# Score products on the whole array, with attention in even entries and projections of a head pair in odd ones

### Which function is being tuned?

```python
def _L1_gnn_ref(seq_inputs, Wq, bq, Wk, bk, Wv, bv, Wf, bf, graph_mask):   # x [16, 512, 384], adj [16, 512, 512]
    q = _heads(seq_inputs @ Wq + bq)                  # [16, 6, 512, 64]
    k = _heads(seq_inputs @ Wk + bk)
    v = _heads(seq_inputs @ Wv + bv)
    scores = jnp.einsum('bhqd,bhkd->bhqk', q, k) / np.sqrt(HEAD_SIZE)
    bias = jnp.where(graph_mask, 0.0, NEG)[:, None]
    probs = jax.nn.softmax(scores + bias, axis=-1)
    ctx = jnp.einsum('bhqk,bhkd->bhqd', probs, v)
    ctx = ctx.transpose(0, 2, 1, 3).reshape(seq_inputs.shape[0], seq_inputs.shape[1], H)
    return ctx @ Wf + bf
h = jnp.maximum(_layernorm(x, axis=-1), 0.0)
x = x + _L0_gnn_ref(h, adj, ...)
h = jnp.maximum(_layernorm(x, axis=-1), 0.0)
x = x + _L1_gnn_ref(h, ..., adj)
```

### Which lines change?

- Scores: for each head three tiles of 128 partitions. `q_both` holds the high part of q on the head's own half and its low part on the other half, `k_twice` the high part of k on both halves, `k_rest` the low part of k on the own half and zeros on the other. Two whole-array products a head replace three half-array ones. Each tile has two slots, used in turn by the head pairs.
- The high and low parts of q and k are written by two instructions of 64 partitions each instead of one of 128. The second half of `k_twice` is filled by a DMA from the first, issued by ScalarE (`double_keys`).
- Order on TensorE: `attend` runs in even entries only, for two entries together and ahead of `turn_prob`; the q and k projections of a head pair run together in entries 1, 5 and 9. The value and output projections and the normalisation move to other entries. For the first graph two of four q and k projections leave the graph stage.
- On ScalarE and VectorE the copies of projections come at the head of the entry after the one in which the product is made; on ScalarE the exponentials come ahead of the copy of transposed probabilities.
- GpSimd's first two gathers of a slot come ahead of its reciprocal root.

```diff
@@ LayerEnd.__init__ @@
-        self.s_hi = [self.at(f"a_s_hi{i}", [P, APAIRS, N], F32R, 8 * weight + i * part) for i in range(2)]
-        self.s_lo0 = self.at("a_s_lo0", [P, APAIRS, N], F32R, 8 * weight + 2 * part)
...
-        self.s_lo1 = behind("a_s_lo1", [P, APAIRS, N], F32R, 2 * part)
+
+        piece = 4 * N
+        inside = [self.at(f"a_half{i}", [P, N], F32R, 8 * weight + i * piece) for i in range(9)]
+        outside = [behind(f"a_half{9 + i}", [P, N], F32R, 2 * part + i * piece) for i in range(3)]
+
+        self.q_both = [inside[0:2], inside[4:6]]
+        self.k_twice = [inside[2:4], [inside[8], outside[0]]]
+        self.k_rest = [inside[6:8], outside[1:3]]
+        self.rest_clear = sem("rest_clear")
+        self.twice_in = [Steps(sem(f"twice_in{g}"), 32) for g in range(APAIRS)]
...
@@ helpers @@
+HALF = (slice(0, P // 2), slice(P // 2, P))
+
+
+def score_slot(b, g):
+    return (b.parity + g) % 2
+
+
+def split_hi(act, le, f, n, bank):
+
+    g, i = n // 2, n % 2
+    out = (le.q_both, le.k_twice)[i][score_slot(f, g)]
+    for a in range(2):
+        own = HALF[a]
+        act.activation(out[a][own, :], bank[own, :], ACT.Identity, bias=le.b_cols[own, i, g:g + 1]
+                       ).then_inc(le.qk_hi.sem, 1)
+
+
+def split_lo(dve, le, f, n, bank):
+
+    g, i = n // 2, n % 2
+    hi = (le.q_both, le.k_twice)[i][score_slot(f, g)]
+    lo = (le.q_both, le.k_rest)[i][score_slot(f, g)]
+    for a in range(2):
+        own, to = HALF[a], HALF[1 - a if i == 0 else a]
+        dve.wait_ge(le.qk_hi.sem, le.qk_hi.done(f, 2 * n + a + 1))
+        dve.scalar_tensor_tensor(out=lo[a][to, :], in0=bank[own, :], scalar=le.b_cols[own, i, g:g + 1],
+                                 in1=hi[a][own, :], op0=ALU.add, op1=ALU.subtract).then_inc(le.qk_lo.sem, 1)
+
+
+def double_keys(act, le, f, g):
+
+    act.wait_ge(le.qk_hi.sem, le.qk_hi.done(f, 4 * g + 4))
+    act.sem_inc(le.alone_act, 1)
+    for a in range(2):
+        tile = le.k_twice[score_slot(f, g)][a]
+        act.dma_start(tile[HALF[1 - a], :].bitcast(F32), tile[HALF[a], :].bitcast(F32)).then_inc(le.twice_in[g].sem, 16)
+
+
+def clear_rest(pool, le):
+    for slot in le.k_rest:
+        for a in range(2):
+            pool.memset(slot[a][HALF[1 - a], :].bitcast(F32), 0.0).then_inc(le.rest_clear, 1)
+    pool.wait_ge(le.rest_clear, 4)
...
@@ graph_phase, scalar @@
-                if at == LAST and pr >= 2:
+                if at == LAST and pr in (2, 3):
                     first_qk_hi(act, le, pr - 2)
+                if (at, pr) == (LAST, 4):
+                    double_keys(act, le, FIRST, 0)
...
@@ dense_phase @@
-        V_AT = (0, 1, 2, 3)
-        LAST_QK_AT = (4, 5)
+        V_AT = {2: (0,), 3: (1, 2), 4: (3,)}
+        OWN_QK_AT = {1: (2, 3), 5: (4, 5)}
+        NEXT_QK_AT = {9: (0, 1)}
         TRANSPOSE_AT = {6: (0, 1), 7: (2,)}
-        QK_AT = (8, 9, 10, 11)
-        PROJECT_AT = (6, 7, 8, 10)
-        NORM_AT = 2
+        PROJECT_AT = {7: 0, 8: 1, 10: 2, 11: 3}
+        RESIDUAL_AT = {8: 0, 9: 1}
+        LAST_RESIDUAL_AT = {10: 2, 11: 3}
+        OWN_DOUBLE_AT = {2: 1, 6: 2}
+        NEXT_DOUBLE_AT = {10: 0}
+        STATS_AT = {0: (0, 1), 2: (2, 3)}
+        SHIFT_AT = 3
+        NORM_AT = {4: (0, 1), 5: (2, 3)}
         SHARE_AT = {1: (0, 1), 2: (2, 3)}
-        EXP_AT = (2, 3, 4, 5)
-        ELU_AT = (3, 4, 5, 6)
+        EXP_AT = (2, 3, 5, 6)
+        ELU_AT = (3, 4, 6, 7)
...
@@ dense_phase, scalar @@
+            def fronts(att, f, e):
+
+                if att is not None:
+                    for n in OWN_QK_AT.get(e, ()):
+                        front_qk(att, n)
+                    for t in V_AT.get(e, ()):
+                        values(att, t)
+                if f is not None:
+                    for k in TRANSPOSE_AT.get(e, ()):
+                        front_transposed(f, k)
+                    for n in NEXT_QK_AT.get(e, ()):
+                        front_qk(f, n)
+
             def slot(att, f, tail, pre):
                 for e in range(E):
+                    fronts(att, f, e - 1)
+                    if att is not None:
+                        exponentials(att, e, 0)
+                        exponentials(att, e, 1)
                     turned = entry_at(att, tail, e, NT)
                     if turned is not None:
                         evacuate(*turned)
+                    if att is not None and e in OWN_DOUBLE_AT:
+                        double_keys(act, le, att, OWN_DOUBLE_AT[e])
+                    if f is not None and e in NEXT_DOUBLE_AT:
+                        double_keys(act, le, f, NEXT_DOUBLE_AT[e])
                     pair = pair_at(att, tail, e, 5)
                     if pair is not None:
                         context_hi(*pair)
-                    if att is not None:
-                        exponentials(att, e, 0)
-                        exponentials(att, e, 1)
...
@@ dense_phase, tensor: scores @@
-                    pe.wait_ge(qk_hi.sem, qk_hi.done(b, 2 * g + 2))
-                    pe.wait_ge(qk_lo.sem, qk_lo.done(b, 2 * g + 2))
-                pe.wait_ge(max_done.sem, max_done.done(b, 2 * e))
+                    pe.wait_ge(qk_hi.sem, qk_hi.done(b, 4 * g + 4))
+                    pe.wait_ge(qk_lo.sem, qk_lo.done(b, 4 * g + 4))
+                    pe.wait_ge(le.twice_in[g].sem, le.twice_in[g].done(b, 32))
                 cols = slice(t * P, (t + 1) * P)
-                for i, (q, k) in enumerate(((s_hi[0], s_hi[1]), (s_hi[0], s_lo[1]), (s_lo[0], s_hi[1]))):
-                    for a in range(2):
-                        rows = slice(64 * a, 64 * a + AE)
-                        mm = pe.matmul(ps_s[a][:, :], q[rows, g, cols], k[rows, g, :], start=i == 0, stop=i == 2)
-                        if i == 2:
-                            mm.then_inc(score_ready.sem, 1)
+                at = score_slot(b, g)
+                for a in range(2):
+                    pe.wait_ge(max_done.sem, max_done.done(b, 2 * e + a - 1))
+                    q = le.q_both[at][a][:, cols]
+                    pe.matmul(ps_s[a][:, :], q, le.k_twice[at][a][:, :], start=True, stop=False)
+                    pe.matmul(ps_s[a][:, :], q, le.k_rest[at][a][:, :], start=False, stop=True
+                              ).then_inc(score_ready.sem, 1)
...
@@ dense_phase, tensor: slot @@
-                    for step, lag in ((turn_prob, NT), (attend, NT + 1)):
-                        entry = entry_at(att, tail, e, lag)
-                        if entry is not None:
-                            step(*entry)
-                    if att is not None and e in V_AT:
-                        values(att, V_AT.index(e))
-                    if att is not None and e in LAST_QK_AT:
-                        front_qk(att, 2 * (APAIRS - 1) + LAST_QK_AT.index(e))
+                    if e % 2 == 0:
+                        for lag in (NT + 2, NT + 1):
+                            entry = entry_at(att, tail, e, lag)
+                            if entry is not None:
+                                attend(*entry)
+                    entry = entry_at(att, tail, e, NT)
+                    if entry is not None:
+                        turn_prob(*entry)
+                    if att is not None:
+                        for t in V_AT.get(e, ()):
+                            values(att, t)
+                        for n in OWN_QK_AT.get(e, ()):
+                            front_qk(att, n)
                     if f is not None:
                         for k in TRANSPOSE_AT.get(e, ()):
                             front_transpose(f, k)
-                        if e in QK_AT:
-                            front_qk(f, QK_AT.index(e))
-                    if tail is not None:
-                        for t in projected_at(e):
-                            project(tail, t)
+                        for n in NEXT_QK_AT.get(e, ()):
+                            front_qk(f, n)
+                    if tail is not None and e in PROJECT_AT:
+                        project(tail, PROJECT_AT[e])
...
@@ dense_phase, vector @@
             def front_qk(f, n):
-                g, i = n // 2, n % 2
-                dve.wait_ge(score_ready.sem, score_ready.done(f, 8 * (g + 1) - 2 * E))
-                dve.wait_ge(qk_hi.sem, qk_hi.done(f, n + 1))
-                dve.scalar_tensor_tensor(out=s_lo[i][:, g], in0=bank("qk", n)[:, :],
-                                         scalar=b_cols[:, i, g:g + 1], in1=s_hi[i][:, g],
-                                         op0=ALU.add, op1=ALU.subtract).then_inc(qk_lo.sem, 1)
+                dve.wait_ge(score_ready.sem, score_ready.done(f, 8 * (n // 2 - 1)))
+                split_lo(dve, le, f, n, bank("qk", n))
...
+                    if tail is not None and e in RESIDUAL_AT:
+                        residual(tail, RESIDUAL_AT[e])
+                    fronts(att, f, e - 1)
...
```

(76 more changed lines are left out.)

### What does the profiler show before the change?

One profiled execution on the slowest core, in us unless ns is written; L12 is line 12 of the kernel. 1 busy time (PEld: TensorE's weight loads), 2 busy tenths in 40 slices (PEclk: granted clock), 3 DMA queues, 4 the chain that ended last, 5 costly groups with the idle time before them and its releaser, 6 DMA issues.

```text
span 1932.3 us, 30372 instructions
## 1 busy us (share of the span) xinstructions
PE 1827.4 (95%) x9744; PEld 1123.6 (58%) x9744; DVE 1440.5 (75%) x2877; ACT 1034.0 (54%) x2392; POOL 542.7 (28%) x474
## 2 busy tenths in 40 slices
PE   4999999999999999888999999999999999999996
PEld 3555555555555555445666666666666666666664
DVE  3888899998899999755767676776667666767652
ACT  4455555444455545326665666566656655665552
POOL 0000011111111011024543554365336534653000
PEclk9999999999999999988999999999999999999997
DMA  3333533334453343423134133312422342232011
GB/s 90 138 133 135 189 136 135 134 137 154 138 208 138 138 154 116 153 86 115 44 120 136 46 108 136 116 65 104 141 87 87 110 140 67 99 120 83 22 40 60
DMA packets 103152, 220.23 MB, mean 114 GB/s; under 512 B 10114, under 2 KB 72084, under 8 KB 102996
## 3 DMA queue, kind: packets, MB, share of 16 engines
q1 hardware_dynamic: 93396, 205.31, 30.7%
q10 hardware_dynamic: 9600, 12.99, 1.9%
HBM read 154.32 MB, written 63.95 MB: 113 GB/s over the span
## 4 chain that ended last, share of the span: by engine, by line
PE 34%; issue 7%; ACT 6%; DVE 5%; DMA 3%; ACTq 1%; DVEq 0%; POOL 0%; SPq 0%
PE a_ps_f L1543 12%; PE a_ps_p L1596 7%; PE a_ps_o L1609 6%; PE a_ps_s L1585 6%; PE a_ps_m L1543 3%; ACT a_prob L1489 2%; DVE a_raw L325 2%; ACT a_h L307 2%; DMA a_rdn_all<-rdn_rows_scratch 1%; DVE a_prob L1675 1%; DMA rdn_rows_scratch<-a_rdnT 1%; ACTq L1465 1%; ACT a_s_hi L1453 1%; ACT a_guest L294 1%; DVE a_res L1713 0%
## 5 line engine op out<-in xcount | busy, mean ns | idle before, releaser
L1175 DVE SCALAR_TENSOR_TENSOR g_prob<-g_g_all,g_qb,g_adjT 128x512 f32<-128x512 f32 x768 | 539.9, 774 | 61.0 <-PE g_ps_o L1046 59.9
L1046 PE MATMUL g_ps_o<-g_prob,g_h 128*33 128x512 f32 x1536 | 377.5, 599 | 9.2 <-DVE g_prob L1175 9.2
L1489 ACT ACTIVATE a_prob<-a_prob,a_neg_max 128x512 f32<-128x512 f32 x384 | 273.5, 714 | 126.4 <-DVE a_neg_max L1675 126.4
L1675 DVE CUSTOM_DVE_ANT_0 a_prob<-a_ps_s,a_mask 128x512 f32<-128x512 f32 x384 | 249.2, 686 | 81.1 <-PE a_ps_s L1585 79.4
L1046 PEld LDWEIGHTS g_ps_o<-g_prob,g_h 128*33 128x33 f32 x1536 | 87.1, 110 | 240.7 <-issue 155.7
L1596 PE MATMUL a_ps_p<-a_ident,a_prob 128*128 128x128 f32 x1536 | 211.4, 281 | 16.2 <-ACT a_prob L1489 16.2
L1596 PEld LDWEIGHTS a_ps_p<-a_ident,a_prob 128*128 128x128 f32 x1536 | 165.9, 142 | 89.3 <-issue 58.9
L1662 DVE SCALAR_TENSOR_TENSOR a_s_lo<-a_ps_f,a_b_cols,a_s_hi 128x512 fp32r<-128x512 f32 x92 | 69.1, 751 | 192.2 <-ACT a_s_hi L1453 160.1
L1609 PE MATMUL a_ps_o<-a_probT,a_v 128*64 128x512 f32 x768 | 207.7, 619 | 3.8 <-DVE a_context L1700 2.6
L725 POOL TENSOR_TENSOR g_rstd<-g_mv,a_minus_half 128x4 f32<-128x4 f32 x16 | 19.2, 1203 | 630.3 <-DVE g_mv L1095 614.9
L1495 ACT ACTIVATE a_probT<-a_ps_p 128x512 f32<-128x512 f32 x192 | 114.1, 594 | 140.8 <-PE a_ps_p L1596 136.9
(11 more groups left out here) (156 smaller groups left out, 3778.8 us busy)
## 6 DMA issues: line engine op xcount, KB each, us to landing
g_g_all<-g_rows_scratch SPq DMA_DIRECT2D x96, 512.0 KB, 5.7
raw_scratch<-g_raw SPq DMA_DIRECT2D x16, 794.0 KB, 3.4
a_raw<-raw_scratch SPq DMA_DIRECT2D x16, 794.0 KB, 7.3
g_xin<-x SPq DMA_DIRECT2D x16, 768.0 KB, 6.2
h_scratch<-g_h SPq DMA_DIRECT2D x16, 768.0 KB, 3.4
gate_scratch<-g_gate SPq DMA_DIRECT2D x16, 768.0 KB, 5.7
a_gate<-gate_scratch SPq DMA_DIRECT2D x16, 768.0 KB, 8.9
a_h<-h_scratch SPq DMA_DIRECT2D x16, 768.0 KB, 9.4
```

Source lines behind the costliest of these rows:

```text
L1046: pe.matmul(ps_o[pr % 2][64 * a:64 * a + GE + 1, :], h2[att.parity][:, m, h], prob[:, n % 8], start=m == 0, stop=m == NT - 1).then_inc(pro ...
L1175: dve.scalar_tensor_tensor(out=prob[:, n % 8], in0=g_all[:, g_slot(b, pr) + a], scalar=qb[p][:, m, h:h + 1], in1=adjT[p][:, m], op0=ALU.ma ...
L1489: act.activation(tile, tile, ACT.Exp, bias=neg_max[:, h, t:t + 1], scale=-1.0, accum_out=den[:, h, t:t + 1]).then_inc(exp_done.sem, 1)
L1675: dve.tensor_tensor_reduce(out=prob[:, prob_slot(b, g, t, a)], in0=ps_s[a][:, :], in1=mask[b.parity][:, t], scale=-1.0 / AE ** 0.5, scalar ...
```

### What were the times without the change?

| | us |
|---|---|
| median of 3 runs | 1930.9 (1929.79 to 1935.47) |
| profiled execution, its own time | 1934.4 |
| its span in the profile | 1932.3 |
| TensorE products busy | 1827.4 (95%) |
| VectorE busy | 1440.5 (75%) |
| ScalarE busy | 1034.0 (54%) |
| GpSimd busy | 542.7 (28%) |
| mean granted TensorE clock | 0.987 |

### What was expected?

The prediction took TensorE to set the pace in the attention stage, busy 955.6 of 980 us. From 1931 us it took 45 saved and added 10 of waits, about 1896; it predicted 1898 us, range 1870 to 1935.

### What happened to the run time?

Change in run time: +1.7%.

The changed kernel took 1963.2 us (median; 1962.08 to 1969.3) against 1932.81 us for the kernel before (1929.79 to 1935.47): a ratio of 1.0169, 95% interval 1.0152 to 1.0187. It is slower by 1.7%, and 28 us above the predicted range.

A forecast was written before the change was run, and what follows sets the result against it.

The forecast's parts named there:

- The saving on TensorE: Attention stage: less time lost at changes between half and whole array, about 2.9 us a slot, some 45 in sixteen.
- such waits: Entries 6 and 7, two products copied in one entry: 12 us of VectorE work against 9 of TensorE; about 10 in all.
- The fear of the bunched copies: Odd entries: TensorE waits for q and k copies made in halves, 1.2 us in each of three; slower 0.15.
- The prediction's other side: TensorE waits for bunched copies or doubled keys in three odd entries, 58 us in all, time about 1944; slower 0.15.

### Why was the prediction wrong?

The kernel became slower, 1963.2 against 1932.8 us, because VectorE's ELU instructions (the activation of a coming graph, two instructions of 0.56 us) came to start right behind GpSimd's two long instructions, the bias add on the residual and the making of the mask, and were held for their length. With those two instructions cut into quarters, and only the semaphore counts altered with them, the changed kernel took 1910.25 us, 1.1% less than the kernel before: 53 us back, more than the whole loss.

- **The saving on TensorE was right, and a little too small.** The prediction took 2.9 us a slot from the changes between half and whole array that fall away, against four whole-array score products in place of three pairs of half-array ones. In the run that had short GpSimd instructions and left out half of the third pair's copies, whose TensorE program is that of the changed kernel, a slot from 1392.31 to 1454.63 holds 1.93 us of idle time and no half clock: 60.4 us of its own. Before, the slot from 1348.19 to 1413.79 (65.6 us, where the prediction reckoned 63) held 1.49 us of idle time: 64.1. That is 3.7 us a slot. Counted by blocks in these two slots, without the waits, the transposes of probabilities fell by 1.8 us (0.84 forecast), attention by 1.1 (0.9) and the projections by 1.8 (1 to 2), while the scores grew by 1.0 (0.24). The Trainium skill, "TensorEngine Tiling (Array Packing)", Key Properties, says that a change of tiling mode drains TensorE, without a price. The trace fits that at one edge: from the last projection product to the scores 0.32 us when they were half-array ones, 0.23 us now. At another edge it does not: the 0.33 us of the first projection product behind half-array attention, which the prediction put down to the change of mode, are 0.32 us behind whole-array transposes as well. No run changed the mode alone.
- **The step that failed: "I charge 0.6 us a slot for such waits."** It was added up from the instructions' usual lengths on VectorE and ScalarE. GpSimd was not looked at, and in the new order VectorE's ELU of entry 4 started 0.04 to 0.09 us behind the start of GpSimd's bias add. Two instructions of 0.56 us then took 3.87 and 2.13 us, and everything behind them on VectorE and ScalarE came late. TensorE's waits in a slot became 0.9 and 4.1 us, of which short GpSimd instructions took away the first and half of the second. Behind the waits another 2.6 us were lost (5.3 us at half clock, worth half as much at full clock). From a slot of 65.6 us, less 3.7, plus 3.5 of further idle time, plus 2.6, come 68.0; measured were 68.3. One stretch of the changed kernel, from 1780.18 to 1843.54, has no ELU in entry 4, since no graph is left to prepare: it took 63.4 us.
- **The hold is one of VectorE by GpSimd.** Each of the two held instructions ended 0.40 to 0.43 us behind the GpSimd instruction that had started first, in 13 slots, and with shorter GpSimd instructions the longest fell to 1.4 us. The Trainium skill, "SBUF — State Buffer", Who interferes with whom, says that a VectorE instruction with two SBUF inputs contends with a GpSimd instruction that reads SBUF, and that the later one is blocked until the first has finished. The trace agrees: the ELU's two inputs are both in SBUF, while row maxima, which have one input in PSUM, kept their 0.68 us beside the same GpSimd work (at 1829.12 in the changed kernel, beside a mask that ran from 1828.65 to 1830.55).
- **The fear of the bunched copies was half right.** The prediction's other side was a wait of 1.2 us in each of three odd entries, for the copies in halves or for the doubled keys, and 1944 us. With the hold cut short, 1.99 us remained in entry 6 and 0.71 us in entry 7, and leaving out half of the third pair's copies took the kernel from 1910.25 to 1886.86 us. So the copies are a second cause, 23 us, part of it shared with what is left of the hold; alone it would have left the change a gain. That gain would have been small: with GpSimd's instructions cut in both kernels it is 14 us (1924.58 against 1910.25), where the prediction added up 35. The doubled keys cost 6.2 us once, in the first slot.
- **Moving the wait does not remove it.** With the transposes of the normalised rows one entry later the kernel took 1977.79 us; TensorE waited 3.3 us a slot in entry 7 instead.
- **The clock's share is 16 us.** With the wait filled by products that nothing reads, the clock stayed up and the changed kernel took 1946.98 us.

What was not tried: another place for the ELU instead of shorter GpSimd instructions, and the third pair's two projections in different entries.

### What carries over to other kernels?

Before moving work on VectorE, lay GpSimd's timeline beside it: an instruction of VectorE with both inputs in SBUF can be held for the whole of a GpSimd instruction, so long GpSimd instructions are better cut where VectorE feeds the engine that sets the pace. Price a new order by what each engine is doing at the moment it reaches the work, not by the sum of usual lengths. A gain on the busy engine is lost twice when it then has to wait long, here 4.08 us: once as the wait, and again as half clock behind it.

### What did the runs show of the hardware that was not expected?

- A 0.56 us VectorE instruction took 3.87 us, 0.42 us past the end of a 3.50 us GpSimd instruction that had started 0.05 us earlier.
- Behind standstills of TensorE of about 4.08 us the granted clock was at half for some microseconds in all 13 slots; behind those of 1.92 to 2.02 us (GpSimd's instructions cut) in 7 of 13; behind those of 0.4 and 1.5 us (half of the third pair's copies left out as well) in none. Useless products in the wait of 4.08 us made the kernel 16 us faster.
- An instruction on 64 partitions took as long as one on 128: 750 against 751 ns on VectorE, 680 against 688 ns on ScalarE.
